# Attention with two three-bank score slots, shared banks for output and for row sums, and K/V up-projection tiles read by VectorE

### What does this kernel compute?

```python
q = (h @ Wq.T).reshape(b, s, 32, 128).transpose(0, 2, 1, 3)
kc = (h @ Wk_down.T).reshape(b, s, 8, 32).transpose(0, 2, 1, 3)
vc = (h @ Wv_down.T).reshape(b, s, 8, 32).transpose(0, 2, 1, 3)
lat = jnp.concatenate([kc, vc], axis=-1).reshape(b, s, 512)
k_cmp, v_cmp = jnp.split(lat, 2, axis=-1)
k = (k_cmp @ Wk_up.T).reshape(b, s, 8, 128).transpose(0, 2, 1, 3)
v = (v_cmp @ Wv_up.T).reshape(b, s, 8, 128).transpose(0, 2, 1, 3)
k, v = jnp.repeat(k, 4, axis=1), jnp.repeat(v, 4, axis=1)
scores = jnp.einsum('bhqd,bhkd->bhqk', q, k) / sqrt(128)
scores = jnp.where(causal, scores, -1e9)
out = jnp.einsum('bhqk,bhkd->bhqd', softmax(scores), v)
attn = out.transpose(0, 2, 1, 3).reshape(b, s, 4096) @ Wo.T
# x = x + layernorm(attn(layernorm(x)))
# x = x + layernorm(base(layernorm(x)) + gated low-rank part)
```

### What was edited?

The four two-bank PSUM tensors become two score slots of three banks each (1536 columns) and one pair of banks. Of that pair one bank holds O for both halves in turn, the other holds Z and then its spread. A head is 12 units (3 and 9) in place of 18, with three entries between scores and P*V in place of five, and 10 buffers P in place of 16. Z is summed in three batches per head in place of four. All items but the first four of K and the first four of V are copied out by VectorE in place of ScalarE; they stand after units 2 and 4 of a head. Both halves' O are copied to SBUF by VectorE, and the reciprocal is taken in two pieces of 256 columns in place of four of 128. The four K items of group 0 are computed inside the last chunk of the down projection, and the last eight steps of the core's own down projection are ordered so that its first four banks are done first. The last spread stands inside the first pass of the output projection.

```diff
     t.W = [A("W%d" % i, [128, 4096], BF16, O_C + i * 8 * KB) for i in range(4)]
 
     t.WKV = [A("WKV%d" % i, [128, 4096], BF16, O_D + i * 8 * KB) for i in range(4)]
-    t.P = [A("P%d" % i, [128, 1024], BF16, O_D + i * 2 * KB) for i in range(16)]
+    t.P = [A("P%d" % i, [128, 1536], BF16, O_D + i * 3 * KB) for i in range(10)]
     t.XRA = A("XRA", [128, 4096], BF16, O_D)
     t.X1R = [A("X1R%d" % i, [128, 4096], BF16, O_D + i * 8 * KB) for i in range(2)]
@@ -120,7 +120,8 @@
     t.R8 = A("R8", [128, 8], F32, O_R + 12 * KB + 32)
     t.VE8 = A("VE8", [128, 8], F32, O_R + 12 * KB + 64)
 
-    t.PS = [nc.alloc_psum_tensor("ps%d" % i, [128, 1024], F32) for i in range(4)]
+    t.PS = [nc.alloc_psum_tensor("ps%d" % i, [128, 1536], F32) for i in range(2)]
+    t.PO = nc.alloc_psum_tensor("po", [128, 1024], F32)
 
     S = nc.alloc_semaphore
 
@@ -201,30 +206,33 @@
 
 
 def half_units(half):
-    units = []
+
+    banks, k0 = [], 16 * half
     if half == 1:
-        for i in range(8):
-            units.append([Piece(2 * i, 0, 0, False), Piece(2 * i + 1, 0, 512, False)])
-    k0 = 16 * half
-    banks = [[0]] + [[i, 16 - i] for i in range(1, 8)]
-    for b in range(0, 8, 2):
-        unit = []
-        for j in range(2):
-            off = j * 512
-            for k in banks[b + j]:
-                unit.append(Piece(k0 + k, 32 * k, off, True))
-                off += 512 - 32 * k
-        units.append(unit)
-    units.append([Piece(k0 + 8, 256, 0, True)])
-    return units
+        banks += [[Piece(i, 0, 0, False)] for i in range(16)]
+    for ks in [[0]] + [[i, 16 - i] for i in range(1, 8)] + [[8]]:
+        one, off = [], 0
+        for k in ks:
+            one.append(Piece(k0 + k, 32 * k, off, True))
+            off += 512 - 32 * k
+        banks.append(one)
+    units = [banks[b:b + 3] for b in range(0, len(banks), 3)]
+    for unit in units:
+        for j, one in enumerate(unit):
+            for p in one:
+                p.off += j * 512
+    return [[p for one in unit for p in one] for unit in units]
 
 
 UNITS = half_units(0) + half_units(1)
 NU = len(UNITS)
-NU0 = 5
-ZB_END = (4, 8, 12, 17)
-NPR = 16
-LAG = 5
+NU0 = 3
+WIDTH = [max(p.off + p.n for p in u) for u in UNITS]
+ZB = {5: (0, 2), 8: (3, 7), 11: (8, 11)}
+NZ = len(ZB)
+NSLOT = 2
+NPR = 10
+LAG = 3
 MASKED = [any(p.strip for p in u) for u in UNITS]
 NMASK = sum(MASKED)
 
@@ -232,7 +240,7 @@
 def zbatch(n):
 
     h, u = divmod(n, NU)
-    return h * 4 + sum(u > e for e in ZB_END)
+    return h * NZ + sum(u > hi for lo, hi in ZB.values())
 
 
@@ -281,39 +289,62 @@
             if p < 4:
                 items += [("V", p, (g % 2) * 4 + i) for i in range(4)]
         for uu in range(4 * NU):
-            if g == 0 and uu < 8:
-                out.append(pre[uu])
-            out.append(("S", g * 4 + uu // NU, uu % NU))
-            if uu % 8 == 5 and uu // 8 < len(items):
-                out.append(items[uu // 8])
+            h, u = g * 4 + uu // NU, uu % NU
+            if h == 0 and u == 0:
+                out.append(pre.pop(0))
+            out.append(("S", h, u))
+            if h == 0 and u < 5:
+                out += [pre.pop(0) for _ in range(3 if u == 0 else 1)]
+            if u in (2, 4) and items and h > 0:
+                out.append(items.pop(0))
+        if g == 0:
+            out += items
     return out
 
 
 ENT = entries()
+INDEX = {e: i for i, e in enumerate(ENT)}
 S_NO = {}
 for _e in ENT:
     if _e[0] == "S":
         S_NO[_e] = len(S_NO)
-HALF_END = {i: (e[1], 0 if e[2] == NU0 - 1 else 1) for i, e in enumerate(ENT)
-            if e[0] == "S" and e[2] in (NU0 - 1, NU - 1)}
-
-
-def inverse_steps():
-
-
-    out, free = {}, 0
-    for e in sorted(HALF_END):
-        j = max(e + LAG + 3, free)
-        for part in range(5):
-            while j + 1 < len(ENT) and ENT[j + 1][0] != "S":
-                j += 1
-            out[j] = (*HALF_END[e], part)
-            j += 1
-        free = j
+LATE = 2
+
+
+def spreads():
+
+    out = {}
+    for h in range(32):
+        out[INDEX["S", h, 5] + 1] = 2 * h
+        out[INDEX["S", h, 11] + 1] = 2 * h + 1
     return out
 
 
-INVERSE = inverse_steps()
+SPREAD = spreads()
+
+
+def half_steps():
+
+
+    out = {}
+
+    def put(j, *what):
+        out.setdefault(j, []).append(what)
+
+    for h in range(32):
+        put(INDEX["S", h, 2] + LATE, "o", h, 0)
+        put(INDEX["S", h, 5] + LATE, "z", h, 0)
+        put(INDEX["S", h, 11] + LATE, "o", h, 1)
+        put(INDEX["S", h, 11] + LATE, "z", h, 1)
+        for half, u in ((0, 5), (1, 11)):
+            e = INDEX["S", h, u] + 1 + LATE
+            put(e, "r", h, half, 0)
+            put(e + 1, "r", h, half, 1)
+            put(e + 1, "s", h, half)
+    return out
+
+
+STEPS = half_steps()
 
 
@@ -568,12 +599,28 @@
                 mm = own_down(c, e, cg)
         if c % 4 == 3:
             mm.then_inc(t.xo_mm, 1)
-    for c in range(8, 32):
+    for c in range(8, 24):
         for e in range(2):
             for cg in range(4):
                 mm = own_down(c, e, cg)
-        if c % 4 == 3 and c < 31:
+        if c % 4 == 3:
             mm.then_inc(t.xo_mm, 1)
+    for e in range(2):
+        for c in range(24, 32):
+            for cg in range(4):
+                mm = own_down(c, e, cg)
+            if e == 1 and c == 27:
+                mm.then_inc(t.xo_mm, 1)
+
+    def k_item(a, b, ps):
+        for j2 in range(2):
+            for pair in range(2):
+                kc = ((2 * b + j2) * 4 + pair) * 512
+                mm = pe.matmul(ps[:, j2 * 512:(j2 + 1) * 512],
+                               t.WUP[:, pair * 1024 + a * 128:pair * 1024 + (a + 1) * 128],
+                               t.KCV[:, kc:kc + 512], start=(pair == 0), stop=(pair == 1))
+        mm.then_inc(t.k_mm, 1)
+
     for i in range(6):
         for c in range(32):
             n = i * 4 + c // 8
@@ -589,47 +636,66 @@
                     mm.then_inc(t.kv_mm, 1)
             if c % 8 == 7 and c < 31:
                 mm.then_inc(t.xr_mm, 1)
-
+            if i == 5 and c in (15, 19, 23, 27):
+                b = (c - 15) // 4
+                if b == 0:
+                    pe.wait_ge(t.wup_ld, 16)
+                    pe.wait_ge(t.kv_ev, 28)
+                if b >= 1:
+                    pe.wait_ge(t.ka_ev, b)
+                k_item(0, b, t.PS[0])
+
+
+    def k_ready(a, n):
+
+        if a == 0:
+            pe.wait_ge(t.ka_ev, n)
+        else:
+            pe.wait_ge(t.kd_ev, (a - 1) * 4 + n)
+
+    def v_ready(p, n):
+
+        if p == 0:
+            pe.wait_ge(t.va_ev, min(n, 4))
+            if n > 4:
+                pe.wait_ge(t.vd_ev, n - 4)
+        else:
+            pe.wait_ge(t.vd_ev, 4 + (p - 1) * 8 + n)
 
     def slot_free(j):
 
-        if j < 2:
-            pe.wait_ge(t.kv_ev, 28)
+        if j == 0:
+            pe.wait_ge(t.ka_ev, 4)
             return
-        kind, a, b = ENT[j - 2]
+        if j == 1:
+            pe.wait_ge(t.kv_ev, 30)
+            return
+        kind, a, b = ENT[j - NSLOT]
         if kind == "S":
-            pe.wait_ge(t.exp_rdy, S_NO[ENT[j - 2]] + 1)
+            pe.wait_ge(t.exp_rdy, S_NO[ENT[j - NSLOT]] + 1)
         elif kind == "K":
-            pe.wait_ge(t.ka_ev, a * 4 + b + 1)
+            k_ready(a, b + 1)
         else:
-            pe.wait_ge(t.va_ev, a * 8 + b + 1)
+            v_ready(a, b + 1)
 
     def front(j):
         kind, a, b = ENT[j]
-        ps = t.PS[j % 2]
+        ps = t.PS[j % NSLOT]
         slot_free(j)
         if kind == "S":
             gk = a // 4
             half = 0 if b < NU0 else 1
-            pe.wait_ge(t.ka_ev, gk * 4 + max(p.kt for p in UNITS[b]) // 8 + 1)
+            k_ready(gk, max(p.kt for p in UNITS[b]) // 8 + 1)
             for p in UNITS[b]:
                 q = (half * 32 + a) * 512
                 mm = pe.matmul(ps[:, p.off:p.off + p.n], t.KF[gk % 2][:, p.kt * 128:(p.kt + 1) * 128],
                                t.Q[:, q + p.q0:q + 512], start=True, stop=True)
             mm.then_inc(t.s_mm, 1)
         elif kind == "K":
-            if a == 0:
-                pe.wait_ge(t.wup_ld, 16)
-            for j2 in range(2):
-                for pair in range(2):
-                    kc = ((2 * b + j2) * 4 + pair) * 512
-                    mm = pe.matmul(ps[:, j2 * 512:(j2 + 1) * 512],
-                                   t.WUP[:, pair * 1024 + a * 128:pair * 1024 + (a + 1) * 128],
-                                   t.KCV[:, kc:kc + 512], start=(pair == 0), stop=(pair == 1))
-            mm.then_inc(t.k_mm, 1)
...
@@ -640,14 +706,18 @@
 
     def zsum(h, lo, hi):
 
+
         half = 0 if hi < NU0 else 1
-        if lo in (0, NU0) and 2 * h + half > 0:
-            pe.wait_ge(t.z_cp, 2 * h + half)
+        if lo in (0, NU0):
+            if 2 * h + half > 0:
+                pe.wait_ge(t.n_rd, 2 * h + half)
+            else:
+                pe.wait_ge(t.kv_ev, 32)
         for u in range(lo, hi + 1):
             buf = t.P[(h * NU + u) % NPR]
```

(193 more changed lines are left out.)

### What did one profiled run look like?

The page is one execution under the profiler, slowest core; times in us unless marked ns, Lnnn a source line. Parts: engine busy times, 40 slices in busy tenths (PEclk is TensorE's granted clock), DMA queues, the critical chain, the costliest instruction groups (busy, mean ns, idle before and its releaser), DMA issues.

```text
span 2470.3 us, 36951 instructions; the slowest of 8 cores (2463.0 to 2470.3 us)
## 1 busy us (share of the span) xinstructions
PE 2340.6 (95%) x13210; PEld 1090.0 (44%) x13464; DVE 972.5 (39%) x1947; ACT 774.5 (31%) x865; POOL 110.2 (4%) x220
## 2 busy tenths in 40 slices
PE   7999999998998998999999999999999999999997
PEld 3344444443443444444444444444445444544443
DVE  0566666422332555555555662011511151113004
ACT  4100000000004887888888871002210121003003
POOL 2000000000051000000000000000000000000000
PEclk9999999999998999999999999999999999999999
DMA  9899999738999999999999963444834464448544
GB/s 152 133 146 145 143 139 161 126 56 146 171 163 110 111 110 112 111 110 109 110 111 111 127 102 120 153 154 153 273 137 162 154 226 145 146 160 295 168 159 192
DMA packets 49007, 358.86 MB, mean 145 GB/s; under 512 B 8833, under 2 KB 8833, under 8 KB 15234
## 3 DMA queue, kind: packets, MB, share of 16 engines
q0 software_dynamic: 22672, 202.36, 57.7%
q1 hardware_dynamic: 26162, 154.12, 18.1%
HBM read 512.63 MB, written 100.66 MB: 248 GB/s over the span
## 4 chain that ended last, share of the span: by engine, by line
PE 84%; ACT 6%; issue 3%; DVE 2%; DMA 2%; DVEq 2%; POOL 0%; ACTq 0%; POOLq 0%
PE ps L767 35%; PE ps L522 17%; PE ps L617 7%; PE ps L585 7%; PE ps L672 7%; ACT P L1254 5%; PE ps L650 3%; PE ps L552 2%; DMA XT<-XTO 2%; PE ps L636 1%; PE ps L722 1%; PE ps L626 1%; DVEq L989 1%; PE ps L469 1%; DVE RZ L991 1%
## 5 line engine op out<-in xcount | busy, mean ns | idle before, releaser
L767 PE MATMUL ps<-W,Q 128*128 128x512 bf16 x4008 | 883.6, 379 | 8.3 <-DVE Q L1097 3.6
L767 PEld LDWEIGHTS ps<-W,Q 128*128 128x128 bf16 x4096 | 400.5, 98 | 485.6 <-issue 6.2
L1254 ACT ACTIVATE P<-ps 128x1024 bf16<-128x1024 f32 (+1 forms) x576 | 524.2, 950 | 104.0 <-PE ps L617 91.4
L522 PE MATMUL ps<-XT,WQ 128*128 128x512 bf16 x1875 | 421.6, 381 | 3.5 <-DVEq L847 0.8
L617 PE MATMUL ps<-Q,KF 128*128 128x512 bf16 (+14 forms) x1495 | 315.0, 312 | 47.0 <-ACT P L1254 25.6
L672 PE MATMUL ps<-P,VF 128*128 128x512 bf16 (+15 forms) x1484 | 311.8, 310 | 5.1 <-ACT VF L1242 1.5
L522 PEld LDWEIGHTS ps<-XT,WQ 128*128 128x128 bf16 x1920 | 183.0, 98 | 228.2 <-issue 19.0
L991 DVE RECIPROCAL RZ<-ps 128x128 f32<-128x128 f32 x256 | 245.2, 958 | 62.5 <-PE ps L685 44.8
L617 PEld LDWEIGHTS ps<-Q,KF 128*128 128x128 bf16 x1536 | 114.6, 97 | 209.3 <-issue 155.7
L585 PE MATMUL ps<-XR,WKV 128*128 128x512 bf16 x753 | 168.0, 383 | 7.4 <-DVE KCV L953 6.6
L672 PEld LDWEIGHTS ps<-P,VF 128*128 128x128 bf16 x1536 | 129.5, 97 | 99.9 <-issue 9.6
(11 more groups left out here) (133 smaller groups left out, 1329.8 us busy)
## 6 DMA issues: line engine op xcount, KB each, us to landing
W<-WOC SPq DMA_DIRECT2D x64, 1024.0 KB, 5.9
W<-BWC SPq DMA_DIRECT2D x64, 1024.0 KB, 5.4
WOC<-WO POOLq DMA_DIRECT2D x32, 1024.0 KB, 163.9
BWC<-BW POOLq DMA_DIRECT2D x32, 1024.0 KB, 563.1
WQ<-WQ POOLq DMA_DIRECT2D x30, 1024.0 KB, 11.2
XS<-XB POOLq DMA_DIRECT2D x24, 1024.0 KB, 12.3
XR<-XTB POOLq DMA_DIRECT2D x24, 1024.0 KB, 13.2
XT<-XTO POOLq DMA_DIRECT2D x16, 512.0 KB, 32.2
```

The lines of the kernel that those rows point to most:

```text
L522: mm = pe.matmul(bank(t, b0 + e), t.WQ[hd % 3][:, c * 128:(c + 1) * 128], t.XT[:, c * 1024 + e * 512:c * 1024 + (e + 1) * 512], start=(c = ...
L767: return pe.matmul(bank(t, p % 2 * 4 + tt), t.Q[:, q:q + 128], t.W[FIRST[p, c // 8] % 4][:, (c % 8) * 512:(c % 8 + 1) * 512], start=(c == ...
L1254: s.activation(t.P[n % NPR][:, 0:wid], t.PS[j % 2][:, 0:wid], AF.Exp, scale=SCALE).then_inc(t.exp_rdy, 1)
```

### What were the times without the change?

| | before |
|---|---|
| device time, median of 3 runs | 2470.52 us (2467.86 to 2472.31) |
| profiled execution, its own time | 2471.47 us |
| its span, slowest core (all cores) | 2470.3 us (2463.0 to 2470.3) |
| granted TensorE clock, by core | 0.990 to 0.992 of full speed |
| TensorE matmul busy | 2340.6 us (95%) |
| VectorE busy | 972.5 us (39%) |
| ScalarE busy | 774.5 us (31%) |
| GpSimd busy | 110.2 us (4%) |
| first and last score matmul | start at 768.5 and 1489.1 us |

### What was expected?

The prediction took TensorE's loop, with VectorE's fixed order now inside it, to bound the heads: +47 us with items, +5 without, about -10 at the start, together about +42 less some slack, giving 2508 us, 2455 to 2545.

### Faster or slower?

Run time went up by 2.5%.

The changed kernel takes 2531.30 us and the kernel before 2470.52 us beside it: a ratio of 1.0247, 95% interval 1.0224 to 1.0270. That is slower by 2.5%, about 61 us. One of the four executions of each kernel (2840.82 and 2727.01 us) fell into a slower state with a lower granted clock; such runs are left out of every time and difference here, and with them the two medians would be 2531.82 and 2471.41 us.

A forecast was written before the change was run, and what follows sets the result against it.

The forecast's parts named there:

- the sum: Whole kernel: heads with two items +47 us, heads without +5, start about -10; together about +42 us, less some slack.
- VectorE stands inside TensorE's loop: Attention heads: TensorE waits on VectorE's program order, with 1.9 us reciprocals and 1.2 us item copies; heads get longer.
- ScalarE no longer binds: Attention heads: with 1536 columns an exponential takes about 1.3 us against 1.45 us of matmuls.
- the head's length: Head with two items, followed in program order: 24.2 us, 1.8 above 22.4, in 26 heads: +47 us.
- A head without items: Six heads without items: near 21.3 us each against about 20.5 before, +5 us together.
- The slack of some 5 us: Taken off the +42 us total for slack in the forecast's own lengths; the prediction itself gives no size.
- the start: Before the heads: 6.6 us wait behind the down projection and 4.6 us for KCV mostly go, about -10 us.
- The strongest way to be faster: Heads: wider units save nearly 2.3 us, VectorE runs ahead; 21.5 us a head, near 2435 us; chance of faster 0.28.

### Why was the prediction right, and where its sizes were off?

The prediction said slower, 2508 us (2455 to 2545); it came to 2531, on the forecast side and within the range. The mechanism held; the loss was 61 us where the sum had 37.

**The main cause, as forecast: VectorE stands inside TensorE's loop.** The kernel is 61 us slower because TensorE waits 107.8 us for VectorE in the whole run: for the copies of the items (the up-projection tiles of K and V), for the bank that the row sums Z share with their spread over the partitions, and for the copies of Z and of O. It waited 11 us for the same before, while the scores' waits for exponentials stayed (25.6 and 26.7 us). What makes VectorE late is the reciprocal, 1.76 us for 256 columns, which stands in its fixed order ahead of the item's copy and of the release of the bank. With copies of 0.42 us in place of the reciprocals, and nothing moved, the kernel took 2448 us, 0.8% below the kernel before, and the waits for the items' copies and for the bank went entirely. Under the real reciprocals the two couplings were priced one by one: the items' copies back on ScalarE gave 42 us, the second batch of row sums one unit later 16 us, both together 56 us, most of the loss: with an earlier start in it, the kernel then stood 0.18% above the kernel before, and its heads took 745 us against 726 before and 798 in the changed kernel. The Trainium skill, in "PSUM — Partial Sum Buffer", section "Engine vs sequencer instructions", says that VectorE and ScalarE work their queues strictly first in, first out. The trace agrees: the first item's copy, whose matmuls ended at 1101.8, starts at 1104.48, when the reciprocal ahead of it ends.

**Right in the main: ScalarE no longer binds.** The forecast said that with 1536 columns the exponential is faster than TensorE's work on a unit (1.3 against 1.45 us). With the exponentials cut to 1024 columns, and their waits down to 0.3 us in 540, the kernel was still 1.5% slower than before. So the wider unit is not the main cause. It is not free either: cutting the exponentials gave 24 us, and 0.45 us of the 1.25 us wait for the reciprocal turned into a wait for an exponential when the batch was moved.

**The term that was mis-sized: the head's length.** The prediction followed one head with two items through the program order and came to 24.2 us, against 22.4 before. It counted from the last O matmul of one head to that of the next, which are these:

```profile
1099.71 0.27 PE L741 MATMUL po<-P,VF 128*128 128x256 bf16 x1
...
1124.72 0.27 PE L741 MATMUL po<-P,VF 128*128 128x256 bf16 x1
```

That is 25.0 us. From the end of the first of them the second item's copy ends after 10.0 us (forecast up to 10) and the second reciprocal of the next half at 1120.37, after 20.4 us (forecast 20.1). The rest, from there to the end of the next last O matmul, took 4.6 us and not 4.1, and TensorE has no idle time in it: 0.5 of the missing 0.8 us is TensorE's own work, put too short. In the first part, the copies of O and Z and the spread took 2.7 us and not 2.1, and shorter reciprocals (1.76 us each, 1.9 forecast) gave some of it back. The copy of O was late because ScalarE had run dry while TensorE waited for the reciprocal, and then had three units in a row; the mask that stands ahead of the copy of O waited for the second of them:

```profile
1122.48 3.92 ACT L1321 ACTIVATE P<-ps 128x1536 bf16<-128x1536 f32 x3 [2.74 <-PE ps L691]
...
1125.37 0.40 DVE L1041 TENSOR_TENSOR P<-P,TRI 128x64 bf16<-128x64 bf16 x3 [0.96 <-ACT P L1321]
```

An exponential of 1536 columns takes 1.45 us by itself, where 1.3 was forecast, and 1.3 in this run of three; three masks take 0.4 us ahead of the copy. With 2.6 us more a head in place of 1.8, in 26 heads, most of the missing 24 us is there (21). A head without items takes 21.9 us, forecast 21.3, by the copies of Z a head apart:

```profile
1459.79 0.69 DVE L1067 CAST ZS<-po 128x512 bf16<-128x512 f32 x1 [4.50 <-PE po L720]
...
1481.72 0.69 DVE L1067 CAST ZS<-po 128x512 bf16<-128x512 f32 x1 [4.50 <-PE po L720]
```

In six such heads that is another 4 us. The slack of some 5 us that the forecast took off its 42 us had no row behind it, and none of it is found in the heads. Against these, the first head's copy of O comes 38.2 us after the first score and not 41.9 as before, 4 us that the forecast had not counted. With these the sum comes within 3 us of the measured 61.

The Trainium skill, in "VectorE: DVE Perf Modes", section "The TRN2 errata", gives ScalarE 172 + n cycles at 1.2 GHz for an instruction that reads PSUM; for 1536 columns that would be an estimate of 1.42 us, and the trace has 1.45.

**Right: the start.** The forecast took 10 us off for the end of the down projection and the wait for KCV. The first score's weights load 9.4 us earlier on the slowest core, 11.7 us by the median of all, and the kernel before with that part of the change alone was 0.46% faster, 11 us. So the heads themselves lost 71 us, and the start hid 9 to 12 of them.

**The strongest way to be faster did not come.** This rival, near 2435 us, said that wider units would save 2.3 us a head and that VectorE would run ahead. VectorE did not: its 58% busy share became 60% (119.89 us in 200), but of a longer head, and where TensorE needs it, it is in a reciprocal. Some saving stood behind it: the waits for VectorE grew by some 97 us and the heads only by 71. TensorE's busy time in the heads was 667.9 us in the kernel before with the changed start and 655.0 us in the changed kernel, so 13 us of it are there; what the wide units give was not measured alone.

**What stays open.** With both couplings eased (items back on ScalarE, the second batch of row sums later), the heads still take 745 us against 726. In that kernel the spread waits 29.6 us for copies of Z (1.2 before) and the scores 37.4 us for exponentials (25.6 before), twice the 19 us together, but how much each costs was not tried alone. And the 2448 us without reciprocals stand beside a kernel before that still pays for its own, and has not the changed start. With that start alone it took 2458 us and waited 9.4 us for the reciprocal; without its reciprocals too it would be near 2449 us, which is an estimate from these two numbers and was not run. So no run shows that the three-bank slots shorten the kernel, even with VectorE out of the way.

### What carries over to other kernels?

Before work is moved from a busy engine to one with idle time, follow the receiver's program order through one round and look for long instructions ahead of what the main engine will wait for: here VectorE was 58% busy and the moved copies still cost 42 us, because a reciprocal of 1.76 us stood ahead of them. A PSUM bank that serves two uses in turn joins their engines; what releases it should be short or come early. And a wait that is taken away can give back less than its length when another stands close behind it: 1.25 us a head gave 0.5.

### What did the runs show of the hardware?

The reciprocal on VectorE is dear by column, not by instruction: 0.958 us for 128 columns and 1.750 for 256, so 6.2 ns for each further column, where the copy of the same 256 columns took 0.42 us. Taking it in two pieces in place of four saved VectorE 22 us (245.2 to 223.4) and made the time that nothing else gets through nearly twice as long. The Trainium skill, in "VectorE: DVE Perf Modes", section "First, the fixed hardware budget", says that the reciprocal divides iteratively with a repeat count of 8. No run here shows the repeat count; the 6.2 ns for each column are what they show. The copy of 1024 columns out of PSUM took 1.19 us on VectorE and 1.02 us on ScalarE.
